# Two-layer graph attention: operands in quarters with products on GpSimd, unit 13 by transfer, and the last rows with beta by load and an accumulating transfer

## The edit

`v1` is made in four quarters of twice the size. From head 1 on, three of a head's four products run on GpSimd, issued when the first bank of the half before has been summed, and so do the `lone` rows of each half; the two factor products of a half become one instruction. Only two product buffers are left, and constants share tiles with late ones. The second compare of unit 10 moves from ScalarE to VectorE. Unit 13's far part is made by an accumulating transfer and no longer by VectorE. At the end beta is loaded into the rows' buffer by a broadcasting transfer, x1 is added to it by an accumulating transfer, GpSimd's additions of beta are gone, VectorE finishes the first two groups ahead of the last sums, GpSimd groups 2 and 3, and VectorE the others. The square root of the first half's statistics is taken before ScalarE's last compare.

```diff
+        QB = 8
+        NQ = NB // QB
...
-        gam_bet = sb("gam_bet", [P, 2 * CH * C1], f32)
-        gam, bet = gam_bet[:, 0:D], gam_bet[:, D:2 * D]
-        agg_prod = sb("agg_prod", [P, 2 * CH * C1], f32)
...
+        late = sb("late", [P, 2 * QB * C1], f32)
...
+        cent_hT = sb("cent_hT", [P, 2 * QB * C1], f32)
...
+        prods = [v.rearrange("p (j b c) -> p j b c", b=2, c=C1) for v in (late[:, :], cent_hT[:, :])]
...
-        DVE_UNITS = (1, 3, 5, 7, 9, 11, 12, 13, 15)
+        DVE_UNITS = (1, 3, 5, 7, 9, 10, 11, 12, 13, 15)
         DVE_CMPS = len(DVE_UNITS)
-        FLIPPED = (1, 3, 13, 14, 15)
-        FIN_STEPS = 7
+        FLIPPED = (1, 3, 14, 15)
+        FIN_STEPS = 5
...
-        VECTOR_GROUPS, POOL_GROUPS, SHARED_GROUPS = (NOG // 2, NOG // 2 + 1), (NOG - 1,), (NOG - 2,)
+        FIRST_GROUPS, POOL_GROUPS, VECTOR_GROUPS, SHARED_GROUPS = (0, 1), (2, 3), (4,), (5, 6, 7)
...
-        V1_STARTS = {c - 4: (0, c) for c in range(5, NCH)}
+        V1_PRODUCTS = {0: (0, 2), 2: (0, 3)}
+        V1_HIGHS = {1: (0, 1), 2: (0, 2), 4: (0, 3)}
+        V1_RESTS = {1: (0, 1), 2: (0, 2), 4: (0, 3)}
+        V1_MIDDLES = {2: (0, 1), 3: (0, 2), 5: (0, 3)}
+        V1_LOWS = {2: (0, 1), 3: (0, 2), 5: (0, 3)}
+        EARLY_MIDDLES = [2]
         for h in range(1, HEADS):
-            for c in range(NCH):
-                V1_STARTS[(2 * h - 1) * PAIRS + 2 + c] = (h, c)
+            at = (2 * h - 1) * PAIRS
+            V1_HIGHS.update({at + 5: (h, 0), at + 7: (h, 1), at + 9: (h, 2), at + 11: (h, 3)})
+            V1_RESTS.update({at + 5: (h, 0), at + 7: (h, 1), at + 10: (h, 2), at + 11: (h, 3)})
+            V1_MIDDLES.update({at + 6: (h, 0), at + 9: (h, 1), at + 11: (h, 2), at + 12: (h, 3)})
+            V1_LOWS.update({at + 6: (h, 0), at + 9: (h, 1), at + 11: (h, 2), at + 12: (h, 3)})
+            EARLY_MIDDLES += [at + 9, at + 11]
+            V1_PRODUCTS[at + 10] = (h, 3)
...
+        def v1_product(eng, waiter, h, q):
+            prod4, _, _ = v1_quarter(q)
+            js = slice(q * QB, (q + 1) * QB)
+            if h * NQ + q >= 2:
+                waiter.wait_ge(v1_made, h * NQ + q - 1)
+            waiter.wait_ge(exps_made, 4 if q else 2)
             bd_h = bd[:, h, js, :]
-            nc.vector.tensor_copy(prod4[:, :, :, DH], bd_h)
+            eng.tensor_copy(prod4[:, :, :, DH], bd_h)
             rows = hx[:, js, h * DH:(h + 1) * DH]
-            nc.vector.tensor_tensor(prod4[:, :, :, 0:DH], rows.unsqueeze(2).to_broadcast([P, CH, 2, DH]),
-                                    bd_h.unsqueeze(3).to_broadcast([P, CH, 2, DH]), ALU.mult)\
+            eng.tensor_tensor(prod4[:, :, :, 0:DH], rows.unsqueeze(2).to_broadcast([P, QB, 2, DH]),
+                              bd_h.unsqueeze(3).to_broadcast([P, QB, 2, DH]), ALU.mult)\
                 .then_inc(v1_prod, 1)
...
-            for to, vector in ((gam, gamma), (bet, beta)):
-                sp.dma_start(to, vector.partition_broadcast(P)).then_inc(gb_in, 16)
-            for u in range(2):
-                sp.wait_ge(x1_stored[u], 16 * (NT // 2))
+            sp.wait_ge(v1_made, HEADS * NQ)
+            sp.dma_start(gam, gamma.partition_broadcast(P)).then_inc(gb_in, 16)
             for g in range(2):
                 sp.wait_ge(cmp_act, (2 * HEADS - 1 + g) * NU)
                 sp.wait_ge(cmp_dve, (2 * HEADS - 1 + g) * DVE_CMPS)
-                sp.dma_start(o_x1_half[g].rearrange("p (t q) d -> p t (q d)", q=2),
-                             x1_dram[:, g * (GB // 2):(g + 1) * (GB // 2)]).then_inc(o_x1[g], 16)
+                sp.dma_start(o_x1_half[g], beta.partition_broadcast(P).unsqueeze(1).to_broadcast([P, GB, D]))\
+                  .then_inc(beta_in[g], 16)
...
+            def add_x1(g):
+                for u in range(2):
+                    pool.wait_ge(x1_stored[u], 16 * (NT // 2))
+                pool.wait_ge(beta_in[g], 16)
+                pool.dma_start(o_x1_half[g].rearrange("p b d -> p (b d)"),
+                               x1_dram[:, g * (GB // 2):(g + 1) * (GB // 2)].rearrange("p t d -> p (t d)"),
+                               accum_op=ALU.add).then_inc(o_x1[g], 16)
...
-            pool.wait_ge(gb_in, 32)
-            for n in range(NOG):
-                if n % (NOG // 2) == 0:
-                    pool.wait_ge(o_x1[n // (NOG // 2)], 16)
-                nc.gpsimd.tensor_tensor(o_x1_rows(n), o_x1_rows(n),
-                                        bet[:, :].unsqueeze(1).to_broadcast([P, OG, D]), ALU.add)\
-                    .then_inc(o_xbeta, 1)
-            pool.wait_ge(o_xbeta, NOG)
-            for k, n in enumerate((*range(NOG // 2), *POOL_GROUPS)):
-                pool.wait_ge(o_norm, k + 1)
+            def summing(h, g):
+                pool.wait_ge(bank_read, (2 * h + g + 1) * BANKS + 1)
+            def rows_for_lone(h, g):
+                if h + g > 0:
+                    pool.wait_ge(head_out, 2 * h + g)
+                nc.gpsimd.tensor_tensor(lone_rows, lone[:, g * GB:(g + 1) * GB].unsqueeze(2).to_broadcast([P, GB, DH]),
+                                        hsum1[:, h:h + 1, 0:DH].to_broadcast([P, GB, DH]), ALU.mult)\
+                    .then_inc(lone_made, 1)
+            for h in range(HEADS):
+                for g in range(2):
+                    for n in range(NU):
+                        if (h, g, n) == (HEADS - 1, 1, 4):
+                            add_x1(0)
+                        if n not in FLIPPED:
+                            add_adjacency(h, g, n)
+                    if (h, g) == (HEADS - 1, 1):
+                        add_x1(1)
+                    summing(h, g)
+                    if g == 0 and h < HEADS - 1:
+                        v1_product(nc.gpsimd, pool, h + 1, 0)
+                        v1_product(nc.gpsimd, pool, h + 1, 1)
+                    if g == 1 and h < HEADS - 1:
+                        v1_product(nc.gpsimd, pool, h + 1, 2)
+                    rows_for_lone(h, g)
+            pool.wait_ge(gb_in, 16)
+            pool.wait_ge(bank_read, (2 * HEADS) * BANKS + 1)
+            for k, n in enumerate(POOL_GROUPS):
+                pool.wait_ge(o_norm, n + 1)
...
-            for c in range(1, 4):
-                v1_high(act, 0, c)
             compare_unit(0, 0, 0, 1)
-            for c in range(1, 4):
-                v1_middle(act, 0, c)
-            v1_high(act, 0, 4)
-            v1_middle(act, 0, 4)
...
-                        if at - 4 in V1_STARTS:
-                            v1_middle(act, *V1_STARTS[at - 4])
+                        if at in EARLY_MIDDLES:
+                            v1_middle(act, *V1_MIDDLES[at])
+                        if (h, g, jj) == (HEADS - 1, 1, PAIRS - 1):
+                            deviation(0)
                         if at > 0:
                             compare_unit(h, g, jj, 1)
-                        if at - 2 in V1_STARTS:
-                            v1_high(act, *V1_STARTS[at - 2])
-            for g in range(2):
-                blk = slice(g * GB, (g + 1) * GB)
-                act.wait_ge(o_aggr, 7 * (g + 1))
-                nc.scalar.activation(std[:, blk], mv[:, blk, 1], ACT.Sqrt, bias=eps[:, :]).then_inc(o_std, 1)
+                        if at in V1_MIDDLES and at not in EARLY_MIDDLES:
+                            v1_middle(act, *V1_MIDDLES[at])
+                        if at in V1_HIGHS:
+                            v1_high(act, *V1_HIGHS[at])
...
+            normalise(0, FIRST_GROUPS + POOL_GROUPS)
+            deviation(1)
+            normalise(1, SHARED_GROUPS)
...
+                factors = ac[:, h, :, g * GB:(g + 1) * GB].rearrange("p k n -> p n k")
+                nc.vector.tensor_tensor(res, res, factors.unsqueeze(3).to_broadcast([P, GB, 2, C1]), ALU.mult)\
+                    .then_inc(fin_steps, 1)
...
-            def fin_lone(h, g):
-                nc.vector.tensor_tensor(far[:, :, 0:DH], lone[:, g * GB:(g + 1) * GB].unsqueeze(2)
-                                        .to_broadcast([P, GB, DH]),
-                                        hsum1[:, h:h + 1, 0:DH].to_broadcast([P, GB, DH]), ALU.mult)\
...
+            def fin_add_lone(h, g):
+                dve.wait_ge(lone_made, 2 * h + g + 1)
+                nc.vector.tensor_tensor(near[:, :, 0:DH], near[:, :, 0:DH], lone_rows, ALU.add)\
                     .then_inc(fin_steps, 1)
...
+            def half_quarter(n):
+                _, prod, dst = v1_quarter(0, slice(n * 4, n * 4 + 4))
+                nc.vector.tensor_copy(dst[:, :, 0, :], prod).then_inc(v1_half, 1)
+                dve.wait_ge(v1_half, 4 * n + 1)
+                nc.vector.tensor_tensor(prod, prod, dst[:, :, 0, :], ALU.subtract).then_inc(v1_half, 1)
+                dve.wait_ge(v1_half, 4 * n + 2)
+                nc.vector.tensor_copy(dst[:, :, 1, :], prod).then_inc(v1_half, 1)
+                dve.wait_ge(v1_half, 4 * n + 3)
+                nc.vector.tensor_tensor(dst[:, :, 2, :], prod, dst[:, :, 1, :], ALU.subtract)\
```

(211 more changed lines are left out.)

12 lines of the change are left out of this document (2 added, 10 removed).

## The computation

```python
h = jnp.maximum(_layernorm(x), 0.0)          # x: (4096, 128), after layer 0
h = (h @ W).reshape(N, 4, 32)
si = jnp.einsum('nhd,d->nh', h, a1); sj = jnp.einsum('nhd,d->nh', h, a2)
e = si[:, :, None] + sj.T[None, :, :]
e = jnp.where(e > 0, e, 0.2 * e)
e = jnp.where(adj[:, None, :] > 0, e, NEG_INF)
attn = softmax(e, axis=-1)
out = jnp.einsum('nhm,mhd->nhd', attn, h).reshape(N, 128)
x = x + gamma * layernorm(out) + beta
```

## Baseline

| | |
|---|---|
| time, median of 3 (lowest to highest) | 717.03 us (715.88 to 718.68) |
| profiled execution: its time, its span | 717.72 us, 715.8 us |
| busy: PE, DVE, ACT, POOL | 618.3, 574.6, 517.0, 122.7 us |
| chain that ended last: PE, DVE, ACT | 46%, 42%, 5% |
| ACT compare of 2048 (L684), mean | 1994 ns |
| DVE `and` of a unit (L1032), mean | 1219 ns |
| DVE exclusive-or of a unit (L1041), mean | 1219 ns |
| DVE sum of a bank (L1053), x8 a half, mean | 560 ns |

### One profiled run, no edit

The page is one execution under the profiler, slowest core; times in us unless marked ns, Lnnn a source line. Parts: engine busy times, 40 slices in busy tenths (PEclk is TensorE's granted clock), DMA queues, the critical chain, the costliest instruction groups (busy, mean ns, idle before and its releaser), DMA issues.

```text
span 715.8 us, 22925 instructions
## 1 busy us (share of the span) xinstructions
PE 618.3 (86%) x9998; PEld 535.4 (75%) x9998; DVE 574.6 (80%) x1043; ACT 517.0 (72%) x479; POOL 122.7 (17%) x150
## 2 busy tenths in 40 slices
PE   0899999999999962999898898997998998999750
PEld 0776666666666642999898898996998987999750
DVE  5884676564664546888999989999989999989988
ACT  1783655555465337999799897998997998997431
POOL 0000010100100110130221212212202302202474
PEclk9999999999999975899999999999999999999985
DMA  7883799998988022673892793866757927938622
GB/s 232 319 298 128 285 383 359 380 349 339 362 308 360 22 76 78 125 151 96 157 205 66 139 208 67 170 154 115 139 136 136 170 83 150 188 89 168 128 87 91
DMA packets 33632, 134.13 MB, mean 187 GB/s; under 512 B 3712, under 2 KB 12800, under 8 KB 24064
## 3 DMA queue, kind: packets, MB, share of 16 engines
q0 software_dynamic: 12672, 46.14, 34.3%
q1 hardware_dynamic: 20000, 86.19, 31.9%
q10 hardware_dynamic: 864, 0.36, 0.2%
HBM read 82.28 MB, written 4.26 MB: 121 GB/s over the span
## 4 chain that ended last, share of the span: by engine, by line
PE 46%; DVE 42%; ACT 5%; issue 4%; DMA 1%; SPq 0%; DVEq 0%; ACTq 0%
PE ps L1340 23%; PE ps L1417 16%; DVE arena_a L1032 9%; DVE arena_a L1023 6%; DVE arena_b L1053 4%; DVE arena_b L1032 4%; PE ps L1298 4%; DVE arena_a L1041 3%; ACT arena_a L684 3%; PE ps L1282 2%; DMA arena_b<-in_x_dram 1%; DVE arena_b L1041 1%; DVE arena_b L1023 1%; DVE arena_b L385 1%; DVE cent_hT L1200 1%
## 5 line engine op out<-in xcount | busy, mean ns | idle before, releaser
L1417 PE MATMUL ps<-arena_b,arena_a 128*128 128x99 bf16 x6144 | 293.7, 209 | 31.1 <-DVE arena_a L1032 25.7
L1417 PEld LDWEIGHTS ps<-arena_b,arena_a 128*128 128x128 fp8e4 x6144 | 282.0, 98 | 37.7 <-issue 17.0
L684 ACT ACTIVATE arena_a<-arena_a,nsj 128x2048 int8<-128x2048 f32 x136 | 263.1, 1994 | 20.3 <-PE ps L1417 19.1
L1340 PE MATMUL ps<-arena_b,adjT 128*128 128x388 bf16 x1024 | 174.4, 327 | 1.5 <-DVE arena_b L834 1.5
L1340 PEld LDWEIGHTS ps<-arena_b,adjT 128*128 128x128 fp8e4 x1024 | 99.0, 97 | 67.8 <-issue 1.8
L1032 DVE TENSOR_TENSOR arena_a<-arena_a,adjT 128x1024 uint32<-128x1024 uint32 x96 | 116.1, 1219 | 15.6 <-ACT arena_a L684 9.8
L570 ACT ACTIVATE adjT<-ps 128x1024 uint16<-128x1024 uint16 x64 | 62.4, 1020 | 84.4 <-PE ps L1298 84.3
L1417 PE MATMUL ps<-arena_b 128*128 128x99 bf16 x2048 | 101.7, 209 | 10.5 <-DVE arena_b L1032 10.2
L536 POOL DMA_DIRECT2D arena_a<-adjT x72 | 64.9, 901 | 261.1 <-PE ps L1417 261.1
L1417 PEld LDWEIGHTS ps<-arena_b 128*128 128x128 fp8e4 x2048 | 95.1, 98 | 11.7 <-issue 5.9
L684 ACT ACTIVATE arena_b<-arena_a,nsj 128x2048 int8<-128x2048 f32 x48 | 93.3, 1995 | 0.2
(11 more groups left out here) (161 smaller groups left out, 464.5 us busy)
## 6 DMA issues: line engine op xcount, KB each, us to landing
arena_a<-in_adj_dram SPq DMA_DIRECT2D x64, 1024.0 KB, 6.9
arena_a<-adjT POOLq DMA_DIRECT2D x72, 512.0 KB, 6.0
arena_a<-si_rows SPq DMA_DIRECT2D x8, 1024.0 KB, 6.9
arena_b<-adjT POOLq DMA_DIRECT2D x16, 512.0 KB, 5.0
arena_b<-in_x_dram SPq DMA_DIRECT2D x4, 512.0 KB, 7.2
arena_b<-in_x_dram SPq DMA_DIRECT2D x16, 128.0 KB, 5.2
x_rows<-arena_b SPq DMA_DIRECT2D x16, 128.0 KB, 2.3
arena_a<-x_rows SPq DMA_DIRECT2D x2, 1024.0 KB, 6.9
```

The costliest lines, as they stand in the source:

```text
L684: last = nc.scalar.activation(unit_i8[slot(u)][:, :, p], srow[g], ACT.Sign, scale=-1.0, bias=nsj[:, h, jj * 4 + 2 * k + p:jj * 4 + 2 * k + ...
L1340: last = nc.tensor.matmul(ps_l0[s % 2][B % 2], adj_f8[:, J // 2, B * P:(B + 1) * P, J % 2], v0[:, J, :], start=(J == 0), stop=(J == NB - 1))
L1417: return nc.tensor.matmul(ps_acc[:, n // 2, at:at + W1], unit_f8[slot(u)][:, n * P:(n + 1) * P, p], v1[:, group].rearrange("q s c -> q (s ...
```

## Timing with the edit

Slower: a run takes 7.7% more time than it did.

The changed kernel takes 770.95 us (median of four runs, 769.59 to 777.51) against 716.62 us before: a ratio of 1.0771, with a 95% interval of 1.0706 to 1.0837. It is 54 us slower, where 19 us faster was forecast. The profiled execution is the slowest of the four, 777.51 us with a span of 775.6 us.

What follows compares the result with a forecast made beforehand. In the second layer TensorE was taken to set the floor and VectorE the pace. From 717 us, 10 for seven halves, 4 for beta by transfer and 5 at the end were subtracted: 698 us, 8 times in 10 between 688 and 709.

Steps and rivals of the forecast that it cites:

- The step that failed: At the kernel's end: loading beta by transfer removes four GpSimd additions (5.24 us) that stood beside VectorE's `and`; 4 us saved.
- The second step: Second layer's halves: some 3 us saved a half, counted as 1.5 because TensorE sets part of the pace and unit 13 waits.
- the loop's gain: Second layer's halves: work taken off VectorE saves some 3 us a half, counted as 1.5, over seven halves 10 us.
- the term of unit 13: Second layer's halves: unit 13 now waits for a transfer, one of two reasons to count 1.5 us a half, not 3.
- the removed blocking: At the end: GpSimd's beta additions stretched VectorE's `and` to 6.49 us from 1.22, TensorE then idle; removing this saves 4 us.
- The end: Kernel's end: fewer GpSimd operations beside the last factors and a shorter list of last groups give about 5 us more.
- The named rival: Second layer: five GpSimd products a head, 3 us each, overrun onto VectorE some 7 us a head; about 725 us; slower 0.05.

## Looking back

### Why the prediction was wrong

**The cause of the slowdown.** Two transfers that the change adds are late, and TensorE stands. One is unit 13's accumulating transfer, the other the 1 MB load of beta at the end. With unit 13 alone given back to VectorE the kernel took 739.2 us, with beta's load alone replaced by one of the same size from x1's rows 726.7, with both 698.3, against 771.0 as changed. So, added to the kernel with neither, unit 13 by transfer costs 28.4 us and beta's load 40.9; together they cost 72.7, and turn a gain of 18 into a loss of 54. (739.2 and 726.7 are single executions.)

**The step that failed: pricing the moved work at nothing.** The prediction said that beta by transfer simply removes GpSimd's additions and so saves 4 us. It counted what left GpSimd and never priced the load that took its place. The kernel before loaded 1 MB of x1 at that same moment in 6.9 us; the new load is not its like. It lands after 30 to 33 us, with 2,048 pieces that all read one 512 byte row: the same number of pieces from addresses of their own landed in 6.9 us, and 16 readings of each of 128 rows in 7.3 and 8.4. (Beta's own place in memory was not varied.) While it runs, unit 13's transfer, issued 0.6 and 0.8 us behind it in the last two halves, lands after 32 and 31 us, and with unit 13 back on VectorE, so that nothing hung on that transfer, TensorE still stood 19.3 and 16.8 us. Each of the last two halves became 26 to 27 us longer.

**The second step, a term mis-sized.** The prediction saw that unit 13 would wait for a transfer, and halved the loop's gain, from 3 us a half to 1.5, for it and for stretches that TensorE bounds. The transfers of the adjacency land in about 6.3 us (median), and unit 13's, with five units' products (7 us) ahead of its use, would have just fitted. But it is issued 0.4 to 1.9 us behind the 1 MB load of the next head's rows and lands after 9.6 to 11.0 us. TensorE waits 2.6 to 4.0 us, and in the one half whose products were read singly the next 96, at first at 1.2 GHz, took another 2.2 us longer; against the kernel without either transfer an ordinary half is 4.7 us longer in the profiled execution (53.9 against 49.2). With the rows' load cut to 64 bytes a partition, unit 13 landed in 6.3 us and the wait was gone. So the term of unit 13 was not half of a gain of 3 us but a loss of 4 to 5 us a half.

**The rest held, in sum better than in its parts.** Without the two transfers the kernel took 698.3 us, and 698 had been forecast for the whole change. In the trace six of the steps from one half's sums to the next's gave 0.7 us each, 4.1 in all, where 1.5 each was counted. The last step gave 3.3, where 5.5 was counted: 1.5 and the 4 of the removed blocking, beside which TensorE had stood only 3.05 us. The end gave 5.0 (5 counted). And 6.3 us came ahead of the first sums, which I had not counted: at the start of the layer TensorE's first product begins 2.0 us earlier, and a wait of 3.4 us behind its first 64 products, while ScalarE made head 0's casts ahead of the next compares, is gone. That this kernel met 698 is therefore partly luck.

**The named rival was the wrong one.** Blocking of VectorE by GpSimd's products was feared, at 3 us a product. They took 1.04 us and lay beside the sums, which kept their 3.9 us. Only the last half's final steps were stretched, the most an addition from 0.70 to 1.65 us and a small product from 0.18 to 1.13 (one row each, in the kernel without the two transfers). The Trainium skill, "SBUF — State Buffer", Who interferes with whom, says that a VectorE instruction with two SBUF inputs contends with a GpSimd instruction that reads SBUF, and that `tensor_reduce` on trn2 never does. The trace agrees with both: the addition has two SBUF inputs, the sums are `tensor_reduce`.

### What to carry to other kernels

Work moved from an engine to a transfer is not removed: look up in the trace which large transfers are issued within a few microseconds of the new one, and compare its landing beside them, not its median, with the work that lies ahead of its use. Do not fan one short row out of HBM into thousands of pieces: the kernel before read beta once into each partition, 128 pieces, which landed after 5.0 us, and 2,048 pieces from many addresses landed after 6.9. When two suspects are found, undo them one by one and together: here either alone left the kernel slower than before (739 and 727 us against 717), and both together made it faster.

### What the runs showed of the hardware

- 2,048 pieces of 512 bytes from one HBM row moved at about 43 GB/s and landed after 28 to 33 us; from addresses of their own they landed in 6.9 us, with times of the kernel equal to those of 8 KB pieces (698.9 and 698.3 us). 128 pieces of 8 KB from one row landed after 9.5 us (median, in the changed kernel).
- During that slow load the DMA engines show mostly 10 to 40% busy, and still an accumulating transfer behind it took 32 us, and in the kernel with unit 13 back on VectorE no instruction packet arrived for 24 us; low busy time of the DMA engines does not mean that a transfer gets through.
- TensorE stood 19.3 us with "issue" as the releaser, in the middle of a run of products, while beta was loaded; with that load replaced the stand was gone. A stand of that kind can come from a data transfer; that instructions were what came late is inferred.
- After 4 us without work TensorE came back at a granted clock of 0.50, and 32 products took 2.85 us in place of 1.60.
